# Transposed scores half a slot behind their maxima, and the FFN one slot earlier

### What does this kernel compute?

```python
# _layernorm without affine parameters; 32 query heads of width 8 share 8 heads of ctx (k = v = ctx)
x = x + tanh(g_xattn) * attention(layernorm(x), ctx, ctx)
x = x + tanh(g_ffn) * ffn(layernorm(x))

def bit_linear(x, w, b):           # rows quantised to 8 bits, weights to -1, 0, 1
    gamma_x = clip(max(abs(x), axis=-1), 1e-5)
    scale_x = 127 / gamma_x
    x_dq = clip(round(x * scale_x), -128, 127) / scale_x
    gamma_w = clip(mean(abs(w)), 1e-5)
    w_dq = clip(round(w / gamma_w), -1, 1) * gamma_w
    return x_dq @ w_dq.T + b

def ffn(x):                        # hidden width 1024
    return bit_linear(silu(bit_linear(x, gate_w, gate_b)) * bit_linear(x, val_w, val_b), out_w, out_b)
```

### Which lines change?

The transposed scores of a batch begin in the second half of the slot behind its maxima (`scores_at` with `OFF` = 4), so each slot's second half works on another batch than its first. Both halves of `values` stand in one slot, the copy and the transposes of the sums a place later or earlier to match, and the denominators earlier in VectorE's list. The FFN's slots move forward by one (`UP` 9, `DOWN` 11); its down results use one bank for the first batches, as bank 7 still serves the small transposes. GpSimd splits q of batch 2 ahead of k of batches 2 to 7, which moves into slot 0 together with the value tiles; the key transposes and the weight sums move by up to a slot.

```diff
--- before.py
+++ after.py
@@ -45,7 +45,8 @@
     PRING = KV
     HB = NB // 2
     HALF = HID // 2
-    UP, DOWN = B + 2, B + 4
+    UP, DOWN = B + 1, B + 3
+    OFF = KV // 2
     SLOTS = DOWN + B
     MEAN = 1.0 / (HID * E)
     WR = 2
@@ -54,8 +55,9 @@
     HQ = 3
     WARM = (12, 4, 2)
     WC = 4
-    K_BANK = (4, 5, 6, 4)
-    SUM_AT = {(0, 3): 0, (1, 2): 1, (2, 1): 2}
+    K_BANK = (4, 6, 6, 6)
+    KEYS_AT = {(1, 2): 1, (1, 3): 2, (2, 0): 3}
+    SUM_AT = {(0, 3): 0, (1, 1): 1, (2, 0): 2}
     XG = ((0, 1), (1, 2), (2, 4), (4, 8))
     LG = ((0, 1), (1, 2), (2, 4), (4, 6), (6, 8))
 
@@ -179,9 +181,9 @@
         for k in range(SLOTS):
             at = [None] * 8
             if k == 4:
-                at[1] = ("bias", 0)
+                at[2] = ("bias", 0)
             if 1 <= k <= B:
-                at[2] = ("max", k - 1)
+                at[1] = ("max", k - 1)
             if 6 <= k < B + 6:
                 at[4] = ("xq", k - 6)
             for place in range(8):
@@ -211,6 +213,15 @@
         def pair_of(q):
 
             return (0, 2, 1, 3)[q // 2], q % 2
+
+        def y_bank(t):
+
+            return 7 if t >= 3 and t % 2 else 6
+
+        def scores_at(k, u):
+
+            n = KV * (k - 1) + u - OFF
+            return (n // KV, n % KV) if 0 <= n < KV * B else None
 
         block = stack.enter_context(nc.Block())
 
@@ -419,8 +430,6 @@
                 norm1_scales(j, 1)
             for i in range(5):
                 split_q(1, i)
-            for i in range(4):
-                split_k_rest(i)
             norm1_scales(2, 0)
             norm1_scales(2, 1)
 
@@ -440,7 +449,7 @@
 
             for k in range(SLOTS):
                 units = [turn[1] for turn in turns[k] if turn and turn[0] == "w"]
-                group = {1: 3, 3: 4}.get(k)
+                group = {1: 3, 2: 4}.get(k)
                 t = k - UP - 1
                 if 1 <= t < B - 1:
                     quantise_hidden(t, 0)
@@ -468,7 +477,9 @@
                         split_q(k + 2, i)
                         if i - 2 < len(units):
                             ternary(units[i - 2])
-                if k == 1:
+                if k == 0:
+                    for i in range(4):
+                        split_k_rest(i)
                     value_tiles()
                 if group:
                     norm1_scales(group, 0)
@@ -550,23 +561,24 @@
                     for u in (2 * p, 2 * p + 1):
                         if turns[k][u]:
                             evacuate(turns[k][u])
-                        if 2 <= k < B + 2:
-                            exps(k - 2, u)
+                        if scores_at(k, u):
+                            exps(*scores_at(k, u))
                     if p == 1 and k + 1 < B:
                         queries(k + 1)
-                    if k == 1 and p < 3:
-                        keys(p + 1)
+                    if (k, p) in KEYS_AT:
+                        keys(KEYS_AT[k, p])
                     if (k, p) in SUM_AT:
                         sum_weights(SUM_AT[k, p])
-                    if UP <= k < UP + B and p % 2 == 0:
+                    if UP <= k < UP + B and p % 2 == 1:
                         silu(2 * (k - UP) + p // 2)
-                    b = k - 3
-                    if 0 <= b < B and p == 0:
+                    b = k - 2
+                    if 0 <= b < B and p == 3:
                         act.wait_ge(pv_full, 2 * b + 2)
                         if b == 0:
                             act.wait_ge(w_summed, 3)
                         nc.scalar.activation(oT[:, b % 2, :], ps[:, 6, :], ACT.Copy).then_inc(oT_done, 1)
-                    if 0 <= b < B and p == 1:
+                    b = k - 3
+                    if 0 <= b < B and p == 0:
                         act.wait_ge(o_full, b + 1)
                         if b >= 2:
                             act.wait_ge(att_done, b - 1)
@@ -828,7 +840,7 @@
                 dve.wait_ge(hg_step, 7 * t + 7)
                 if t >= 2:
                     dve.wait_ge(y_out[t % 2], 16 * (t // 2))
-                nc.vector.scalar_tensor_tensor(y[:, t % 2, :], ps[:, 6 + t % 2, 0:E], hgam[:, t, 6:7], x2[:, t, :],
+                nc.vector.scalar_tensor_tensor(y[:, t % 2, :], ps[:, y_bank(t), 0:E], hgam[:, t, 6:7], x2[:, t, :],
                                                ALU.mult, ALU.add).then_inc(y_done, 1)
 
             def weights_step(k, p):
@@ -841,7 +853,7 @@
                         weight_scale(turn[1])
 
             for k in range(SLOTS):
-                pair = {0: 2, 2: 3}.get(k)
+                pair = {1: 2, 2: 3}.get(k)
                 t = k - UP
                 early = k - 4 if k - 4 < B - 1 else B
                 if 1 <= t <= B:
@@ -882,6 +894,8 @@
                 if k == 3:
                     bias_parts(1)
                 x_scales(k - 5, 6)
+                if 3 <= k < B + 3:
+                    denominators(k - 3)
                 if k < B:
                     row_max(k, 1)
                 weights_step(k, 1)
@@ -905,8 +919,6 @@
                             quantise_hidden(t - 1, half, i)
                 if t == 0:
                     hidden(0)
-                if 3 <= k < B + 3:
-                    denominators(k - 3)
                 if 0 <= t < B:
                     h_max(2 * t)
                 if k < B:
@@ -979,8 +991,8 @@
                     pe.wait_ge(k_first, 4)
                 else:
                     pe.wait_ge(k_rest, 4)
-                if j == 3:
-                    pe.wait_ge(k_ready, 1)
+                if j >= 2:
+                    pe.wait_ge(k_ready, j)
                 for i in range(2 * PAIRS):
                     b, p = 2 * j + i // PAIRS, i % PAIRS
                     last = nc.tensor.transpose(ps[:, K_BANK[j], :].bitcast(BF16)[:, i * S:(i + 1) * S],
@@ -1016,8 +1028,8 @@
 
             def scores_b(b, q):
                 n = KV * b + q
-                if n == 0:
-                    pe.wait_ge(k_ready, 4)
+                if q == 0:
+                    pe.wait_ge(max_out[b % 2], 32 * (b // 2 + 1))
                 if n >= 2:
                     pe.wait_ge(exp_done, n - 1)
                 p, e = pair_of(q)
@@ -1029,6 +1041,9 @@
             def values(b, half):
 
                 pe.wait_ge(exp_done, KV * b + PAIRS * (half + 1))
+                if half == 0 and b == 0:
+                    pe.wait_ge(k_ready, 4)
+                    pe.wait_ge(v_done, 4)
                 if half == 0 and b >= 1:
                     pe.wait_ge(o_done, b)
                 for q in range(PAIRS * half, PAIRS * (half + 1)):
@@ -1076,14 +1091,16 @@
             def down(t):
                 if t == 0:
                     pe.wait_ge(o_done, B)
-                if t == 1:
+                elif t < 3:
+                    pe.wait_ge(y_done, t)
+                elif t == 3:
                     pe.wait_ge(misc_free, len(order))
-                if t >= 2:
+                else:
                     pe.wait_ge(y_done, t - 1)
                 for r in range(NB):
                     if r % HB == 0:
                         pe.wait_ge(hqT_done, 2 * t + r // HB + 1)
-                    last = nc.tensor.matmul(ps[:, 6 + t % 2, 0:E], hqT[:, t % 2, r, :], outT[:, r, :], start=(r == 0), stop=(r == NB - 1))
+                    last = nc.tensor.matmul(ps[:, y_bank(t), 0:E], hqT[:, t % 2, r, :], outT[:, r, :], start=(r == 0), stop=(r == NB - 1))
                 last.then_inc(y_full, 1)
 
             def keep_warm(bank, n):
@@ -1103,22 +1120,18 @@
                     for u in (2 * p, 2 * p + 1):
                         if turns[k][u]:
                             turn_of(turns[k][u])
-                        if 2 <= k < B + 2:
-                            if u == 0:
-                                pe.wait_ge(max_out[k % 2], 32 * ((k - 2) // 2 + 1))
-                                if k == 2:
-                                    pe.wait_ge(v_done, 4)
-                            scores_b(k - 2, u)
+                        if scores_at(k, u):
+                            scores_b(*scores_at(k, u))
                     if p == 0 and 3 <= k < B + 3:
-                        values(k - 3, 1)
-                    if p == 1 and 3 <= k < B + 3:
                         outputs(k - 3)
-                    if p == 2 and 2 <= k < B + 2:
+                    if p == 1 and 2 <= k < B + 2:
                         values(k - 2, 0)
+                    if p == 3 and 2 <= k < B + 2:
+                        values(k - 2, 1)
                     if p == 1 and k + 1 < B:
                         queries(k + 1)
-                    if k == 1 and p < 3:
-                        keys(p + 1)
+                    if (k, p) in KEYS_AT:
+                        keys(KEYS_AT[k, p])
                     if k == 0:
                         keep_warm(6, WARM[2])
                     n = 2 * (k - UP) + 1 + p // 2
```

### Where does the old version spend its time?

How to read it: one execution, slowest core, us unless ns; L and a number is a source line. 1 busy time by engine, 2 the same in 40 slices (tenths; PEclk the granted TensorE clock), 3 DMA queues, 4 the chain that set the end, 5 groups by cost and what they waited for, 6 DMA issues and landing times.

```text
span 149.8 us, 3079 instructions
## 1 busy us (share of the span) xinstructions
PE 120.9 (81%) x995; PEld 63.6 (42%) x999; DVE 113.1 (76%) x282; ACT 91.8 (61%) x173; POOL 93.7 (63%) x168
## 2 busy tenths in 40 slices
PE   4975968279989794984878989797998899999552
PEld 4974747146546352333253413222223444343331
DVE  6979795772899839477998996352898978887881
ACT  3050738947989893485887888877545165335440
POOL 5349886686277297288974458754766975557610
PEclk9999599975899998699999999999999999999999
DMA  5599500000000000000000000000000001110112
GB/s 137 117 389 413 176 0 4 0 4 7 0 2 11 0 2 2 4 0 4 0 4 4 2 9 13 0 0 0 0 0 7 2 33 35 35 37 5 34 35 70
DMA packets 5236, 5.99 MB, mean 40 GB/s; under 512 B 2533, under 2 KB 4709, under 8 KB 4965
## 3 DMA queue, kind: packets, MB, share of 16 engines
q1 hardware_dynamic: 4181, 5.54, 10.8%
q10 hardware_dynamic: 1040, 0.26, 0.8%
HBM read 4.60 MB, written 1.05 MB: 38 GB/s over the span
## 4 chain that ended last, share of the span: by engine, by line
PE 40%; POOL 17%; DVE 17%; ACT 11%; issue 10%; DMA 3%; POOLq 0%; DVEq 0%; ACTq 0%
PE ps L1038 7%; PE ps L1059 6%; PE ps L1025 5%; DVE neg_max L674 4%; PE ps L1013 4%; PE ps L1061 4%; PE ps L954 3%; PE ps L1086 3%; ACT probs L523 3%; DMA ctx_sb<-in_ctx 3%; PE ps L1001 2%; PE ps L1072 2%; POOL q_nat L318 2%; PE ps L1045 2%; DVE hgam L789 2%
## 5 line engine op out<-in xcount | busy, mean ns | idle before, releaser
L674 DVE TENSOR_REDUCE neg_max<-ps 128x8 f32<-128x1024 f32 x32 | 38.7, 1213 | 4.2 <-PE ps L1013 4.1
L523 ACT ACTIVATE probs<-ps 128x512 f32<-128x512 f32 x64 | 34.8, 591 | 6.1 <-PE ps L1025 5.3
L1025 PE MATMUL ps<-q_stack,k_stack 50*128 50x512 bf16 x64 | 17.1, 404 | 4.6 <-ACT probs L523 3.9
L583 ACT ACTIVATE hqT<-ps 128x512 bf16<-128x512 bf16 x16 | 8.7, 594 | 19.2 <-PE ps L1072 19.2
L1059 PE MATMUL ps<-gvT,xqT 128*128 128x512 bf16 x60 | 18.4, 382 | 1.6 <-DVE w_sb L783 1.1
L1013 PE MATMUL ps<-k_stack,q_stack 48*128 48x128 bf16 x256 | 14.1, 231 | 5.7 <-DVE neg_max L674 4.9
L1038 PE MATMUL ps<-probs,v_tiles 128*32 128x512 f32 x128 | 17.9, 632 | 0.3 <-ACT probs L523 0.3
L1013 PEld LDWEIGHTS ps<-k_stack,q_stack 48*128 48x128 bf16 x256 | 8.7, 99 | 18.4 <-issue 17.5
L783 DVE TENSOR_TENSOR w_sb<-gate,ps 128x512 f32<-128x512 f32 x16 | 10.9, 680 | 5.2 <-ACT gate L530 5.2
L398 POOL TENSOR_SCALAR w_sb<-w_sb,hgam 128x1024 f32<-128x1024 f32 x7 | 7.8, 1118 | 10.0 <-DVE hgam L807 10.0
L504 ACT ACTIVATE w_round<-ps,w_gam 128x512 f32<-128x512 f32 x12 | 8.3, 688 | 8.1 <-PE ps L954 6.5
(11 more groups left out here) (117 smaller groups left out, 238.1 us busy)
## 6 DMA issues: line engine op xcount, KB each, us to landing
w_sb<-in_L_ffn_gate_w SPq DMA_DIRECT2D x1, 1024.0 KB, 8.6
w_sb<-in_L_ffn_val_w SPq DMA_DIRECT2D x1, 1024.0 KB, 11.6
w_sb<-in_L_ffn_out_w SPq DMA_DIRECT2D x1, 1024.0 KB, 13.6
out<-y SPq DMA_DIRECT2D x8, 128.0 KB, 1.7
x_sb<-in_x SPq DMA_DIRECT2D x1, 512.0 KB, 9.5
ctx_sb<-in_ctx ACTq DMA_DIRECT2D x1, 256.0 KB, 3.9
x_sb<-in_x SPq DMA_DIRECT2D x2, 128.0 KB, 3.3
x_sb<-in_x SPq DMA_DIRECT2D x1, 256.0 KB, 4.0
```

The lines of the kernel that those rows point to most:

```text
L523: nc.scalar.activation(probs[:, n % PRING, :], ps[:, 4 + n % 2, :], ACT.Exp, scale=SCALE).then_inc(exp_done, 1)
L674: nc.vector.tensor_reduce(neg_max[:, b % 2, :].rearrange("s (e pg) -> s e pg", e=2)[:, :, p * G:(p + 1) * G], ps[:, at:at + 2, :].rearrang ...
L1025: nc.tensor.matmul(ps[:, 4 + n % 2, :], k_stack[row:row + ROWS, b, p, :], q_stack[row:row + ROWS, b, p * G * S:(p + 1) * G * S], start=Tru ...
```

### How long did it take before?

| what | value |
|---|---|
| time, median of 2 runs | 154.57 us (154.42 to 154.72) |
| the profiled execution | 151.58 us, span 149.8 us, mean granted clock 0.954 |
| PE busy | 120.9 us (81%) |
| VectorE busy | 113.1 us (76%) |
| GpSimd busy | 93.7 us (63%) |
| ScalarE busy | 91.8 us (61%) |
| PE busy in 120 to 130 us | 9.79 us of 10 |
| DMA issues of maxima into `q_stack` (L250), 16 | 604 to 808 ns each, median 618 |

### What was expected?

No single engine was taken to bound attention (PE and ScalarE both busy 8.7 us of 10), PE alone from about 120 us. 154.6 - 3.1 - 1 + 1 = 151.5, less a little idle PE time: 151.3 us, range 148.2 to 154.6.

### Did it help?

Run time went up by 2.5%.

The changed kernel takes 157.64 us (median of 11 runs) where the kernel before takes 153.96 us (10 runs): a ratio of 1.0254, 95% interval 1.0187 to 1.0322. The forecast was 151.3 us.

A forecast was written before the change was run, and what follows sets the result against it.

The forecast's parts named there:

- The end of attention loses half a slot: End of attention: the first FFN unit runs beside the last four exponentials instead of behind all of them, saving 3.1 us.
- sixteen exponentials behind the last maxima: Attention's end, 90 to 100 us: after the last maxima, sixteen exponentials with their transposed scores and values are left.
- comes off the end, since PE has all the FFN still to do behind it: Start of the FFN: half of a 6.2 us slot, 3.1 us, was to shorten the whole kernel.
- Slot 1 longer by perhaps 1 us: Slot 1 gains four exponentials, 2.4 us of ScalarE; after filling ScalarE's gaps they lengthen it by perhaps 1 us.
- The ramp, 1 us gained by q ahead of k: Ramp: q of batch 2 comes about 4 us earlier, but key transposes wait for k; 1 us gained.
- The strongest way to the other side: Seven slots: PE waits 0.7 us each for the maxima, 4.9 us back, ending near 156 us; no separate chance given.
- The chance of 0.09 for slower: Whole kernel: probability 0.09 of slower by over 2%, beside 0.5 for faster by over 2% and 0.41 within 2%.
- The base of the sum: Whole kernel before the change: 154.6 us, the time from which the forecast's gains and losses were counted.

### Why was the prediction wrong?

The main cause. Hidden is the FFN's inner array (the SiLU of the gate times the value), which VectorE makes in two products per batch and GpSimd quantises. With the FFN one slot earlier, GpSimd quantises hidden 0 ahead of the second layernorm of batch 6, and hidden 1 ahead of that of batch 7, while VectorE takes the row scales of batch 6 ahead of the next hidden product. VectorE then stood idle for 2.21 us although that product's operands were there (the gate by 111.0 us), and the row scales took 1.3 us more; the product began at 115.61 us instead of 112.00 us. PE, whose next up matmuls need the PSUM bank that the product reads, stood idle for 4.53 us (111.9 to 116.4 us), and its clock was granted at 0.50, which is 1.2 GHz, from 113 to 126 us. With only these orders on GpSimd and VectorE set right and everything else left as changed, the kernel took 153.73 us, a ratio of 1.003 (0.9978 to 1.0082) to the kernel before, where the whole change had 1.0254 (1.0187 to 1.0322). With the FFN alone put back to slot 10 the ratio was 1.0086 (1.0014 to 1.0158). Whether the new orders would also speed up the kernel before was not tried; PE waits 0.55 us at this product there.

The sum in the profiled pair. At the last transposes of maxima the changed kernel is 0.73 us behind; at GpSimd's first quantisation of hidden it is level (110.11 against 110.15 us); at the up matmuls behind the late product it is 3.61 us behind (116.43 against 112.82 us), which is the wait; at the first transposes of hidden 4.24 us and at the second down matmuls 7.46 us (129.36 against 121.90 us), most of the further 3.9 us being the half clock; at the last down matmuls 7.83 us. The clock's part was also tried by itself: with matmuls of ones in the hole the clock stayed at 1.00 there, and from the last transposes of maxima to the last down matmuls it was 60.0 instead of 63.2 us, with the transposes of hidden as late as in the changed kernel. The Trainium skill, "TensorE: Matmul & The Clock Gate", section "HAM oscillation — how this bites in real kernels", describes a kernel whose waits for transfers between bursts of matmuls are long enough that each next burst starts at the low clock. The trace shows the same behind a wait for another engine: eight down matmuls take 1.89 us behind the hole and 1.05 us later.

Point by point:

- "The end of attention loses half a slot", 3.1 us off the end. This is the step that failed first. The scores did move, but the last exponential ended at 101.88 us instead of 101.61 us, and the first SiLU began at 103.19 instead of 102.92 us: nothing gained instead of 3.1 us (counted from the last transposes of maxima, the last exponential ends after 11.2 instead of 11.7 us, which is 0.5 us). ScalarE works in order, so no SiLU can run ahead of the last exponential, and the exponentials did not come faster: the last twelve took from 91.0 to 101.9 us, where the last twelve before took from 92.4 to 101.6 us. The prediction counted sixteen exponentials behind the last maxima of the kernel before; ScalarE's rows show fourteen there, and twelve after the change, so that it was ahead by two and not by four. The trace shows two things in the way. The maxima's DMA, needed half a slot sooner, made PE wait 0.92 us; and the earlier up matmuls stand on PE between the last scores. How the loss divides between them was not tried. The 3.1 us are missing also where the orders are set right, at a ratio of 1.003.
- The half slot "comes off the end, since PE has all the FFN still to do behind it". The profile gave PE's pace from 120 us on, where it is the bound; at the FFN's start the order on GpSimd and VectorE sets the pace, and the prediction did not ask what the earlier FFN would stand ahead of on those two engines: it put this at nothing. That is the larger error. It cost 3.6 us of waiting and up to 3.9 us of half clock in the pair of profiles, and about 2.2% by the runs (1.0254 against 1.003), some 3.5 us.
- Slot 1 longer by perhaps 1 us. The number fits: from the first to the second transposes of maxima it is 13.7 us instead of 12.7 us. Slot 2 grew too (14.7 instead of 12.0 us), and the slots behind it took nearly all of it back, to 0.73 us at the last maxima. But the clock stood at 1.2 GHz from about 28 to 41 us in the changed kernel and from about 32 to 39 us in the kernel before, which had another such stretch near 60 us; so what the moved exponentials themselves cost is not shown.
- The ramp, 1 us gained by q ahead of k. The direction held: q of batch 2 came 4.2 us earlier and PE started on it 1.6 us earlier, and with that part alone undone the kernel took 159.09 us, a ratio of 1.0367 against 1.0254, in intervals that overlap; so the gain is likely and its size is open.
- The strongest way to the other side, a wait of 0.7 us for the maxima in each of seven slots, was not the way it went: the trace shows that wait in the last such slot (0.92 us) and 0.19 us in the first. PE also waited 0.77 us in slot 1 and 0.33 us in slot 6 for VectorE's split of the maxima, ahead of their transposes, which it did not before; together this is 2.2 us and not 4.9 us. That this way ended near 156 us, close to the measured 157.64 us, is luck: the time was lost elsewhere.
- The chance of 0.09 for slower was too small. A slot moved on five engines that each work in order has many places to collide, and at the FFN's start the prediction weighed only PE's and ScalarE's order. The base of the sum, 154.6 us, was the median of two runs; ten runs gave 153.96 us, so the base is not where it failed.

VectorE's wait can be read as a rule of order. The Trainium skill, "TensorE: Matmul & The Clock Gate", section "Architectural detail: the array is 16× 32×32, not 1× 128×128", says that ScalarE and VectorE take their instructions strictly in order. The trace agrees: VectorE idled 2.21 us at the row scales of batch 6 with the next product ready behind them.

What stays open: why the half slot brings nothing even with the orders set right (1.003). The late last exponential is shown; its causes are read from the trace and were not separated.

### What carries over to other kernels?

When a stage is moved earlier, write down for every engine what its first instructions now stand ahead of, down to the small ones of the stage that is ending; a chain through two engines of minor load (here GpSimd, then VectorE) can hold the busiest one. An earlier start counts only from the instruction that could not run before, here the first SiLU behind the last exponential, and not from the first matmul that moves. Price a hole on PE twice: once as idle time, and once for the clock, which may stand at half behind it (here 4.5 us of idle time, and about 10 us of work at 1.2 GHz).

### What did the runs show of the hardware?

The stretches of the kernel after around the hole, in single steps (PE's busy us first, the granted clock third from the end):

```profile
111.00:113.00 2.00, 0.90 (x4) 0.18 (x3) 1.10 (x4) 0.04 (x1) 1.65 (x4) 0.99 0.00 0
113.00:115.00 2.00, 0.00 (x0) 0.00 (x0) 0.63 (x3) 0.00 (x0) 1.75 (x4) 0.50 0.00 0
...
123.00:125.00 2.00, 1.78 (x8) 0.85 (x7) 0.79 (x2) 0.00 (x0) 1.30 (x3) 0.50 0.00 0
...
126.00:127.00 1.00, 1.00 (x6) 0.27 (x5) 0.90 (x6) 0.00 (x0) 0.00 (x0) 0.69 0.02 5
```

PE went idle at 111.9 us; the clock was at 0.50 in 113 to 115 us and still so in 123 to 125 us, though PE had been busy again since 116.4 us.

The clock does not fall at the same places in each run. One and the same idle time of 1.5 us near 70 to 72 us stands in the trace of the changed kernel and in that of the kernel with added matmuls; in the first the clock stayed at 1.00, and in the second it fell to 0.55 on average in 72 to 82 us. With the row scales of batch 6 alone moved, the clock fell to 0.50 behind an idle time of 1.45 us; with both orders set right, it stayed at 1.00 behind 1.56 and 1.27 us. Runs of the kernel before with a mean clock of 0.954 took 151.5 to 151.8 us, and others, at 0.91, 153.6 to 154.2 us; three at 0.955 took 152.8 to 153.0 us, so that the mean clock doesn't say everything. So a change of about one per cent in such a kernel can't be read from one pair of profiles.
